# Attention softmax inside a mixture-of-experts pipeline: a silu, a product and some matmuls change their places

## The edit

On TensorE the down projection of step k+3 moves between units 9 and 10, the gate projection of step 9 ahead of the transpose for the maximum, the up projection of step 9 behind it, and the gate projection of step 10 comes from its own step to just ahead of the sum. ScalarE computes the silu of step 7 behind the exponential of unit 5, VectorE the product of step 7 behind the maximum of unit 8; before, both stood behind the softmax.

```diff
@@ TensorE, body
-                            projections(f, k)
+                            if last or k != at + 4:
+                                gate_projection(f, k)
+                            up_projection(f, k)
...
                         scores(b, 8)
                         scores(b, 9)
+                        down(f, k + 3 - LAG_D, first)
                         scores(b, 10)
                         scores(b, 11)
-                        down(f, k + 3 - LAG_D, first)
+                        gate_projection(f, k + 3)
                         max_row(b)
-                        gate_projection(f, k + 3)
+                        up_projection(f, k + 3)
                         max_all(b)
-                        up_projection(f, k + 3)
                         down(f, k + 4 - LAG_D, first)
+                        gate_projection(f, k + 4)
                         sum_all(b)
@@ ScalarE, body
-                    if not first or k >= 2:
+                    if (last or k != at + 1) and (not first or k >= 2):
                         silu(f, k, first)
...
                             exps(b, u)
                             if u == 1:
                                 upper(f, k + 1 - LAG_H, first)
+                            if u == 5:
+                                silu(f, k + 1, first)
                         factor(b)
@@ VectorE, body
-                    if not (first and k < 2):
+                    if not (first and k < 2) and (last or k != at + 1):
                         product(f, k)
...
                             shift(b, u)
                             if u == 6:
                                 weigh(f, k + 1)
+                            if u == 8:
+                                product(f, k + 1)
                         maximum(b)
```

## The computation

```python
x = x + layernorm(attention(layernorm(x)))        # one head, causal
    # scores = q @ k.T / sqrt(128), masked
    # w = exp(scores - m) / sum(exp(scores - m)); m and the sum go over the whole 1024x1024 map
x = x + layernorm(ffn(layernorm(x)))
    # y      = sum over 8 experts of weight * (silu(h @ wg[e]) * (h @ wu[e])) @ wd[e], the two best of 8 count
    # shared = (silu(h @ swg) * (h @ swu)) @ swd
    # ffn    = y + shared
```

## Baseline

| what | us |
|---|---|
| the profiled execution | 389.23 |
| its span in the trace | 387.4 |
| TensorE busy in the span | 352.9 (91%) |
| VectorE busy | 256.3 (66%) |
| ScalarE busy | 257.5 (66%) |
| share of TensorE on the chain that ended last | 63% |
| one silu of 128x512 (line 941), mean | 0.588 |
| one product (line 1283), mean | 0.686 |
| one matmul of a projection on the chain (lines 299 to 301 at 263.85 to 264.31 us) | 0.23 |
| TensorE busy in 255 to 260 us and in 260 to 265 us, of 5 us each | 4.62 and 4.14 |

### One profiled run, no edit

How to read it: one execution, slowest core, us unless ns; L and a number is a source line. 1 busy time by engine, 2 the same in 40 slices (tenths; PEclk the granted TensorE clock), 3 DMA queues, 4 the chain that set the end, 5 groups by cost and what they waited for, 6 DMA issues and landing times.

```text
span 387.4 us, 5771 instructions
## 1 busy us (share of the span) xinstructions
PE 352.9 (91%) x1776; PEld 281.5 (73%) x1776; DVE 256.3 (66%) x595; ACT 257.5 (66%) x651; POOL 217.7 (56%) x247
## 2 busy tenths in 40 slices
PE   2897786989999999989999999999999999999992
PEld 2576664768877878768867868767878877887881
DVE  4678575655676885755686894855637885584761
ACT  4764855755898856656798956656697856555651
POOL 4865953503588665403579665411668475666762
PEclk9999998999999999999999999999999999999997
DMA  7910002840310008510210006730220009650000
GB/s 214 255 57 1 1 2 82 220 137 28 95 43 0 2 30 236 146 56 29 85 52 3 27 27 177 177 84 20 70 78 0 29 29 247 175 181 26 29 0 27
DMA packets 27438, 30.74 MB, mean 79 GB/s; under 512 B 3112, under 2 KB 16144, under 8 KB 27408
## 3 DMA queue, kind: packets, MB, share of 16 engines
q1 hardware_dynamic: 26832, 30.24, 27.4%
q10 hardware_dynamic: 576, 0.13, 0.2%
HBM read 28.14 MB, written 2.23 MB: 78 GB/s over the span
## 4 chain that ended last, share of the span: by engine, by line
PE 63%; ACT 13%; DVE 12%; POOL 6%; issue 5%; POOLq 0%; DVEq 0%; ACTq 0%
PE SC L622 6%; PE UB L299 5%; PE GB L299 5%; PE UB L300 5%; PE UB L301 5%; PE GB L301 5%; PE GB L300 5%; PE DB L697 5%; PE DB L700 5%; PE DB L698 4%; ACT OT L851 4%; PE SC L588 2%; ACT E L910 2%; POOL rs L387 2%; ACT Y L875 2%
## 5 line engine op out<-in xcount | busy, mean ns | idle before, releaser
L470 POOL TENSOR_TENSOR H_l<-work,H_h 128x512 fp32r<-128x512 f32 (+1 forms) x112 | 144.3, 1290 | 129.4 <-ACT H_h L935 112.0
L935 ACT ACTIVATE H_h<-work 128x512 fp32r<-128x512 f32 (+1 forms) x112 | 70.4, 628 | 19.6 <-DVE work L1283 16.8
L1270 DVE TENSOR_TENSOR work<-UB,WS 128x512 f32<-128x512 f32 x88 | 60.4, 686 | 32.3 <-PE UB L301 30.2
L941 ACT ACTIVATE GB<-GB 128x512 f32<-128x512 f32 x88 | 51.5, 588 | 28.2 <-PE GB L301 27.6
L1283 DVE TENSOR_TENSOR work<-work,GB 128x512 f32<-128x512 f32 x88 | 60.4, 686 | 7.2 <-issue 4.4
L299 PE MATMUL GB<-Y_h,Wg_h 128*128 128x512 f32 (+1 forms) x112 | 47.9, 428 | 0.5 <-DVE wT L1261 0.5
L299 PE MATMUL UB<-Y_h,Wu_h 128*128 128x512 f32 (+1 forms) x112 | 45.1, 403 | 2.5 <-DVE work L1285 1.8
L697 PE MATMUL DB<-H_h,Wd_h 128*128 128x512 f32 (+1 forms) x112 | 45.1, 403 | 0.5 <-ACT OF L949 0.5
L301 PE MATMUL GB<-Y_h,Wg_l 128*128 128x512 f32 (+1 forms) x112 | 44.9, 400 | 0.0
L700 PE MATMUL DB<-H_l,Wd_h 128*128 128x512 f32 (+1 forms) x112 | 44.2, 395 | 0.4 <-POOL H_l L470 0.4
L300 PE MATMUL GB<-Y_l,Wg_h 128*128 128x512 f32 (+1 forms) x112 | 44.5, 397 | 0.0
(11 more groups left out here) (224 smaller groups left out, 660.3 us busy)
## 6 DMA issues: line engine op xcount, KB each, us to landing
WS<-wT_rows SPq DMA_DIRECT2D x32, 256.0 KB, 4.0
WS<-wT_rows SPq DMA_DIRECT2D x16, 224.0 KB, 4.4
WS<-wT_rows SPq DMA_DIRECT2D x16, 192.0 KB, 3.7
WS<-wT_rows SPq DMA_DIRECT2D x16, 160.0 KB, 4.0
WS<-wT_rows SPq DMA_DIRECT2D x16, 128.0 KB, 4.3
out<-X SPq DMA_DIRECT2D x8, 256.0 KB, 2.3
X<-in_L_attn_x SPq DMA_DIRECT2D x3, 512.0 KB, 5.3
WS<-wT_rows SPq DMA_DIRECT2D x16, 96.0 KB, 3.3
```

What stands on the lines that cost most here:

```text
L470: nc.gpsimd.tensor_tensor(H_l[0:r, q, :], H[0:r, q, :], H_h[0:r, q, :].bitcast(F32), ALU.subtract).then_inc(lo_ready, 1)
L935: nc.scalar.activation(H_h[0:r, k % RING, :], H[0:r, k % RING, :], ACT.Copy).then_inc(hi_ready, 1)
L941: nc.scalar.activation(GB[s % 3][:, :], GB[s % 3][:, :], ACT.Silu).then_inc(s_ready, 1)
L1270: v.tensor_tensor(TU[:, s % 2, :], UB[s % 2][:, :], WS[:, w, :], ALU.mult).then_inc(u_used, 1)
```

## On the chip

New time over old: 1.0209, so slower.

The changed kernel takes 399.32 us in the median of 6 runs (397.29 to 400.18), the kernel before 391.37 us in the median of the 6 beside it (389.69 to 393.23). The ratio is 1.0209, interval 1.0179 to 1.0239: 2.1% slower, some 8 us. In a second set of runs the changed kernel took 397.62 us against 391.52 us of the kernel before in that set, ratio 1.0147 (1.0108 to 1.0187). The profiled execution after took 399.13 us, with a span of 397.3 us.

The account below looks back on a forecast made before the run. TensorE sets the pace, but in the later softmaxes waits for a loop of score banks, maximum and exponential. A 2.15 us delay less 0.7 us gives about 1.45 us per softmax, 4.4 us for three: 397.2 us, range 393.8 to 400.2.

Parts of the forecast that it names:

- The direction and the cause: Later softmaxes: a silu between the exponentials of units 5 and 6 costs load, silu, load back, 3.1 us; slower by over 1%, chance 0.56.
- The delay: Tail of each later softmax: comes about 2.15 us later, from ScalarE's late exponential of unit 6 and VectorE's product.
- The product's term: VectorE, between the maxima of units 8 and 9: a product of 0.69 us where 0.33 us was idle adds some 0.35 us.
- the load's: ScalarE, units 5 to 6: two loads of 1.28 us around the silu start the exponential of unit 6 about 1.8 us later.
- against 0.7 us of matmuls already done: TensorE, each later softmax: matmuls brought forward, with step 10's gate projection, take 0.7 us off the 2.15 us, leaving about 1.45 us.
- The filled hole: TensorE, between units 9 and 10: the moved down projection replaces 0.58 us idle; some 0.6 to 0.7 us per softmax to win.
- The size: Three later softmaxes: about 1.45 us lost in each, 4.4 us for all three, giving 397.2 us.
- The rival: ScalarE: no load added, silu fits the idle 1.28 us, matmuls fill their holes, about 391.2 us; no separate chance given.

## Looking back

### Why the prediction was right, and where it was not

- **The direction and the cause.** The prediction said that a silu among the exponentials brings a table load to it and one back, and that they delay the exponential of unit 6 and the scores of unit 8. Shown: six more loads of 1.283 us, 3.21 us from the end of one exponential to the start of the next where 1.28 us had been free, and TensorE waiting 2.13 us instead of 0.22 us. With a plain copy in the silu's place, and all else of the change kept, the six loads are gone and the kernel takes 391.12 us against 391.20 us before. The two loads per softmax are the main cause of the loss.
- **The delay.** Predicted: 1.8 us from ScalarE (two loads and the silu, 3.14 us, less 1.28 us of idle time are 1.86 us) and 0.35 us from the product, 2.15 us per softmax. Measured at full clock: 2.04 to 2.10 us, of which 1.92 us in the third softmax go with the loads; with the copy in the silu's place, product and new order together leave 0.16 to 0.18 us. The product's term was too large, the load's a little too small, and the two misses nearly cancel.
- **The step that failed: "against 0.7 us of matmuls already done".** The prediction took 0.7 us off per softmax, 2.1 us in all, for the gate projection of step 10 that is done early. Next to nothing comes off: the stretches from one softmax to the next take 69.54 and 70.53 us after, 69.56 and 70.60 us before. The early projection fills 0.70 us in which TensorE would stand idle ahead of the sum, and TensorE is ahead by 0.7 us up to step 14 behind it. At the up projection of step 16 all but 0.05 us of that is lost: it waits for the product of step 14, which comes 21.2 to 21.6 us behind the sum in either kernel. Behind the third softmax the silu on ScalarE comes last, which is busy 12.5 us of 13 with the squares and normalisations behind the attention; behind the first two VectorE's statistics for the next sequence come last. The prediction had seen that TensorE is busy with attention matmuls behind the sum, and took it for the bound of the whole stretch. Putting the projection back into its own step leaves the time at 399.41 us.
- **The filled hole.** The 0.7 us were to be won by filling the 0.58 us in which TensorE stood idle between units 9 and 10. The new order of the matmuls alone takes 390.58 us, ratio 0.9998: the chain of maximum, exponential and bank sets the softmax's length, and the idle time turns up ahead of the sum, 0.70 us of it.
- **The size.** The forecast was 4.4 us more; two sets of runs of the changed kernel, each beside the kernel before, measured 8.0 and 6.1 us. Without the 2.1 us that were taken off, the sum would have been 6.45 us, and the three softmaxes at full clock make 6.2 us. That 399.32 us lie only 2.1 us above the forecast of 397.2 us is in part luck: the sum was put on top of 392.89 us, the median of three runs of the kernel before, and the median of six is 391.37 us. In the profiles, from the first score to the end of the span, the kernel before takes 315.0 us and the changed kernel 321.5 us with one fall of the granted clock behind the pause and 322.3 us with two; a fall costs 0.4 to 0.6 us. What else lies in the 8.0 us is not settled: the start, ahead of all that was changed, varies by up to 4.2 us between profiles, with the granted clock there, and the medians do not tell it apart.
- **The rival** that both functions are served without a switch fell with the count of loads, 6 to 9 at the silu's line and 3 to 6 at the exponentials'.

The Trainium skill, "ScalarE: Activation LUTs", section "What ACT_TABLE_LOAD costs", gives some 1283 ns for the load and about 1380 ns of drain for each switch. The trace agrees on the load, 1.283 us; a drain is not seen, as the load starts 0.02 us behind the exponential's last instruction and the silu 0.02 us behind the load. By the page's 2.66 us a switch the delay would have been 2 x 2.66 + 0.58 - 1.28 = 4.6 us (an estimate); it was 1.93 us, and the measurement decides.

### What to carry to other kernels

Before an activation is moved into a gap on ScalarE, look whether its neighbours use the same table; the loads in a trace show it. If they do not, the gap must hold the function and two loads, here 3.2 us and not 0.6 us. The Trainium skill has this as a rule in "ScalarE: Activation LUTs", section "Table sets: the hidden batching unit": batch calls by set. This case bears it out with 1.92 us per softmax. And work that is brought forward on the busiest engine is a gain only if no other engine sets the pace further on: follow the stretch to the next place where that engine waits, and ask which engine comes last there.

### What the runs showed of the hardware

A pause of TensorE of 2.1 us (0.19 us busy in a stretch of 2.30 us) was followed by a granted clock of 0.50 to 0.54, the lower of its two levels, in some softmaxes and not in others, at the same place of the same kernel: in one of three in the first profile of the changed kernel, in two of three in its second, and in two of three with the gate projection of step 10 put back. With a second pause of 0.70 to 0.95 us close behind, it fell in all three (0.50 over 5 us in the third), in one of them before the second pause began. With the pause filled by matmuls without use it stayed at 1.00, and the softmaxes took 19.8 to 20.1 us.
